# Wq times keys and values times Wo by heads of 64 rows in a cross-attention and feed-forward block

## What was changed

A and the turned VW are computed by heads: each float32 matmul takes 64 rows, even heads from partitions 0 to 63 into one PSUM bank, odd heads from 64 to 127 into another, for both sequences at once (156 columns). KB and VB lose their zero blocks. Values times Wo is computed turned (Wo times values, VWT, 256 x 1248), copied by ScalarE to SBUF, turned back by 128 x 128 transposes, and then split as before. Both products use the same banks in turn, so each Wo times values waits for the subtraction of the Wq times keys before it. The order on TensorE, ScalarE and VectorE is written anew.

```diff
-        KB = place("KB", [P, B, PAIRS, PAIRW], F32, o_xn1 + QC * XN - B * PAIRS * PAIRW * 4)
-        VB = place("VB", [P, PAIRS, B, PADW], F32, o_e)
+        KB = place("KB", [P, PAIRS, B, KEYS], F32, o_xn1 + QC * XN - HB)
+        VB = place("VB", [P, PAIRS, B, KEYS], F32, o_e)
+        VWT = place("VWT", [P, DK, B, KT * P], F32, o_e + HB + PAIRS * D * 4)
...
-        AJ = [(b, k, g) for b in range(B) for k in range(DK) for g in range(AG)]
-        A_BANK = (7, 5, 6, 4, 7, 5, 6, 4, 7, 5, 6, 4)
-        VWJ = [(b, m) for b in range(B) for m in range(0, KT, 2)]
+        AJ = [(g, k) for g in range(len(VG)) for k in range(DK)]
+        JB = [((7, 5), (6, 4))[n % 2] for n in range(len(AJ))]
+        VWJ = [(b, m) for m in range(0, KT, 2) for b in range(B)]
...
             def a_high(n):
...
+                act.wait_ge(pe_a, 2 * n + 2)
+                for s in range(2):
+                    act.activation(heads_in(A_all[:, :, 0, AJ[n][1], :], n, s), heads_out(n, s),
+                                   ACT.Copy).then_inc(a_hi, 1)
+
+            def wo_out(n):
+                act.wait_ge(pe_wv, 2 * n + 2)
+                for s in range(2):
+                    act.activation(heads_in(VWT[:, AJ[n][1], :, :], n, s), heads_out(n, s),
+                                   ACT.Copy).then_inc(wv_put, 1)
...
             def wq_times_keys(n):
...
+                elif n >= 2:
+                    pe.wait_ge(wv_put, 2 * n - 2)
+                for i in range(i0, i0 + pairs):
+                    for s in range(2):
+                        half, at = slice(HD * s, HD * s + HD), PAIRW * (i - i0)
+                        mm = pe.matmul(ps[:, JB[n][s], at:at + PAIRW], wqT[half, i, P * k:P * k + P],
+                                       KB[half, i, :, :].rearrange("p b j -> p (b j)"), start=True, stop=True)
...
+            def wo_times_values(n):
...
+                pe.wait_ge(a_lo, 2 * n + 2)
+                for i in range(i0, i0 + pairs):
+                    for s in range(2):
...
+                        mm = pe.matmul(ps[:, JB[n][s], at:at + PAIRW], Wo_s[half, i, P * k:P * k + P],
+                                       VB[half, i, :, :].rearrange("p b j -> p (b j)"), start=True, stop=True)
...
+            def turn_values(n):
...
+                pe.wait_ge(wv_put, 2 * DK * (g + 1))
...
+                elif n >= 2:
+                    pe.wait_ge(vw_lo, n - 1)
                 for r in range(2):
...
+                    for k in range(DK):
+                        at = D * r + P * k
+                        mm = pe.transpose(ps[:, VW_BANK[n], at:at + P], VWT[:, k, b, P * (m + r):P * (m + r) + P],
+                                          ident[:, :])
                 mm.then_inc(pe_vwp, 1)
...
-            for n in range(3):
-                wq_times_keys(n)
+            wq_times_keys(0)
+            wq_times_keys(1)
             queries(3)
...
+            wo_times_values(0)
+            wo_times_values(1)
             turn_x(2)
             turn_x(3)
...
+            turn_values(0)
+            turn_values(1)
+            wq_times_keys(2)
+            wq_times_keys(3)
             queries(4)
...
+            wo_times_values(2)
+            wo_times_values(3)
+            for n in range(2, 6):
+                turn_values(n)
+            wq_times_keys(4)
+            wq_times_keys(5)
             queries(5)
...
+            wo_times_values(4)
+            wo_times_values(5)
             queries(6)
+            for n in range(6, 10):
+                turn_values(n)
             for g in range(3):
                 scores(0, g)
```

More of the change, by code:

```diff
@@ L60, in flamingo_block @@
     PAIRW = 2 * KEYS
-    PADW = P + PAIRW + P
     QT = 2
@@ L122, in flamingo_block @@
         AB = DK * PACK * 4
-        Ah = [place(f"Ah{b}", [P, DK, PACK], F32R, o_a + 2 * AB * b) for b in range(B)]
-        Al = [place(f"Al{b}", [P, DK, PACK], F32R, o_a + 2 * AB * b + AB) for b in range(B)]
+        A_all = place("A_all", [P, B, 2, DK, PACK], F32R, o_a)
+        Ah, Al = ([A_all[:, b, a, :, :] for b in range(B)] for a in range(2))
         top[0] += 2 * AB * B
@@ L156, in flamingo_block @@
         Wkv_s = place("Wkv_s", [P, DK, 2 * INNER], F32, o_vw + 8192)
-        wqT = place("wqT", [P, PAIRS, D], F32, o_vw + 3 * 8192)
-        ksq = place("ksq", [KEYS, B, INNER], F32, o_vw + 4 * 8192)
+        wqT = place("wqT", [P, PAIRS, D], F32, o_vw + 4 * 8192)
+        ksq = place("ksq", [KEYS, B, INNER], F32, o_vw + 3 * 8192)
         kn = place("kn", [KEYS, B, INNER], F32, o_a)
@@ L162, in flamingo_block @@
         cz = place("cz", [J, B, D], F32, o_a + 2 * AB + 4096)
-        KB = place("KB", [P, B, PAIRS, PAIRW], F32, o_xn1 + QC * XN - B * PAIRS * PAIRW * 4)
-        assert B * PAIRS * PAIRW * 4 <= (QC - 2) * XN
-        VB = place("VB", [P, PAIRS, B, PADW], F32, o_e)
-        Wo_s = place("Wo_s", [P, PAIRS, D], F32, o_e + PAIRS * B * PADW * 4)
-        assert o_e + PAIRS * B * PADW * 4 + PAIRS * D * 4 <= o_top
+        HB = PAIRS * PAIRW * 4
+        KB = place("KB", [P, PAIRS, B, KEYS], F32, o_xn1 + QC * XN - HB)
+        assert HB <= (QC - 2) * XN
+        VB = place("VB", [P, PAIRS, B, KEYS], F32, o_e)
+        Wo_s = place("Wo_s", [P, PAIRS, D], F32, o_e + HB)
+        VWT = place("VWT", [P, DK, B, KT * P], F32, o_e + HB + PAIRS * D * 4)
+        assert o_e + HB + PAIRS * D * 4 + DK * B * KT * P * 4 <= o_top
         Wmh = place("Wmh", [P, DK, ITER], F32R, o_xn)
@@ L328, in flamingo_block @@
             sem, ("pe_v", "vb_ready", "nullv_put", "pe_vwp", "vw_hi", "vw_lo"))
+        pe_wv, wv_put = sem("pe_wv"), sem("wv_put")
         search_pe, search_dve, ck_copied, flag_ready, wc_cut = map(
@@ L345, in flamingo_block @@
         PG = [(k0, min(k0 + 4, KT)) for k0 in range(0, KT, 4)]
-        AG = len(VG)
-        AJ = [(b, k, g) for b in range(B) for k in range(DK) for g in range(AG)]
-        A_BANK = (7, 5, 6, 4, 7, 5, 6, 4, 7, 5, 6, 4)
-        VWJ = [(b, m) for b in range(B) for m in range(0, KT, 2)]
+        AJ = [(g, k) for g in range(len(VG)) for k in range(DK)]
+        JB = [((7, 5), (6, 4))[n % 2] for n in range(len(AJ))]
+        VWJ = [(b, m) for m in range(0, KT, 2) for b in range(B)]
         VW_BANK = [(2, 3)[n % 2] for n in range(len(VWJ))]
@@ L364, in hidden_bank, with heads_out, heads_in @@
             return BH[n % 2] if n < 2 * FT else BH[n % 4]
[L366 to L370, removed]
+        def heads_out(n, s):
+            pairs = VG[AJ[n][0]][1]
+            return ps[:, JB[n][s], 0:pairs * PAIRW].rearrange("p (i b j) -> p b i j", i=pairs, b=B)
+        def heads_in(tensor, n, s):
+            i0, pairs = VG[AJ[n][0]]
+            return tensor[:, :, PAIRW * i0:PAIRW * (i0 + pairs)].rearrange(
+                "p b (i s j) -> p b s i j", i=pairs, s=2)[:, :, s, :, :]
         block = es.enter_context(nc.Block())
@@ L554, in _ @@
             pool.wait_ge(pe_czT, 1)
[L555 to L558, removed]
+            pool.memset(VWT[:, :, :, PACK:], 0.0).then_inc(zeroed, 1)
             def xn_low(c):
@@ L598, in wp_low @@
                                        ALU.subtract).then_inc(wp_lo, 1)
-            pool.wait_ge(xn_lo, 1)
-            for i in range(PAIRS - 4, PAIRS, 2):
-                pool.memset(VB[:, i:i + 2, :, :], 0.0).then_inc(zeroed, 1)
             xn_low(1)
@@ L732, in values @@
                 i0, n = VG[g]
-                act.wait_ge(zeroed, 1 + (i0 + n + 1) // 2)
                 act.wait_ge(pe_v, g + 1)
[L735 to L739, removed]
+                act.activation(VB[:, i0:i0 + n, :, 0:J],
+                               ps[:, VBK[g], 0:n * B * J].rearrange("p (i b j) -> p i b j", i=n, b=B),
+                               ACT.Copy).then_inc(vb_ready, 1)
             def key_blocks(b):
-                act.wait_ge(zeroed, 1)
                 act.wait_ge(qk_ready, 1)
@@ L746, in key_blocks @@
                     act.wait_ge(pe_kT, PAIRS * b + 4 * g + 4)
[L747 to L750, removed]
+                    act.activation(KB[:, 4 * g:4 * g + 4, b, :],
+                                   ps[:, KTB[b][g], 0:4 * KEYS].rearrange("p (i j) -> p i j", i=4), ACT.Copy,
+                                   scale=qk).then_inc(kb_put, 1)
             def a_high(n):
[L753 to L757, removed]
+                act.wait_ge(pe_a, 2 * n + 2)
[7 more added lines that the diff above has]
+                                   ACT.Copy).then_inc(wv_put, 1)
             def values_out(n):
@@ L890, in _ @@
             squares(2)
-            for n in range(3):
-                a_high(n)
+            a_high(0)
             later_norm()
             first_z(1, 0, 2)
+            a_high(1)
             squares(3)
-            a_high(3)
[L897 to L905, removed]
+            wo_out(0)
+            first_z(1, 2, 4)
+            wo_out(1)
+            values_out(0)
+            values_out(1)
+            a_high(2)
+            xn_high(2)
+            a_high(3)
             query_norms(0)
-            a_high(9)
```

(130 more changed lines are left out.)

## The computation

```python
q = layer_norm(x) @ Wq                       # 256 -> 1024 = 16 heads x 64
k, v = split(layer_norm(ctx) @ Wkv)          # 77 keys, 1024 each
k, v = append_null(k, null_kv[0]), append_null(v, null_kv[1])   # 78 keys
q = l2_normalize(q) * q_scale
k = l2_normalize(k) * k_scale
attn = softmax(einsum('bhid,bhkd->bhik', q, k) * 8)
out = layer_norm(einsum('bhik,bhkd->bhid', attn, v) @ Wo)
x = x + tanh(g_xattn) * out
```

## Where the time went without the edit

| what | before |
|---|---|
| median of 3 runs | 331.99 us (331.53 to 333.49) |
| the profiled execution: time, span | 331.69 us, 329.9 us |
| PE, PEld busy | 97%, 86% |
| DVE, ACT, POOL busy | 68%, 50%, 36% |
| granted TensorE clock | 1.00 |
| chain that ended last | PE 88%, DVE 6%, ACT 3% |

### Profiler output for the unedited kernel

The page is one execution under the profiler, slowest core; times in us unless marked ns, Lnnn a source line. Parts: engine busy times, 40 slices in busy tenths (PEclk is TensorE's granted clock), DMA queues, the critical chain, the costliest instruction groups (busy, mean ns, idle before and its releaser), DMA issues.

```text
span 329.9 us, 5052 instructions
## 1 busy us (share of the span) xinstructions
PE 321.1 (97%) x1889; PEld 285.0 (86%) x1889; DVE 224.6 (68%) x513; ACT 164.5 (50%) x339; POOL 119.1 (36%) x121
## 2 busy tenths in 40 slices
PE   7989999999989999999999999999999999999995
PEld 6388998789869898989888889998889998889995
DVE  3499985465977878887688965568576675642691
ACT  2687855474453556463765644235455425542411
POOL 2531011005413642876234752250531522830121
PEclk9999999999999999999999999999999999999999
DMA  7990000070000000000000000000000019100011
GB/s 271 378 311 1 3 0 0 0 256 0 0 2 0 1 2 0 1 3 0 2 1 2 0 0 2 0 2 0 0 3 1 2 48 233 39 0 2 0 66 68
DMA packets 10004, 14.02 MB, mean 42 GB/s; under 512 B 1244, under 2 KB 8826, under 8 KB 9850
## 3 DMA queue, kind: packets, MB, share of 16 engines
q1 hardware_dynamic: 9905, 13.66, 12.8%
q0 software_dynamic: 64, 0.01, 0.0%
q10 hardware_dynamic: 8, 0.00, 0.0%
HBM read 11.58 MB, written 2.10 MB: 41 GB/s over the span
## 4 chain that ended last, share of the span: by engine, by line
PE 88%; DVE 6%; ACT 3%; DMA 1%; issue 1%; ACTq 0%; POOL 0%; POOLq 0%; DVEq 0%
PE ps L1468 19%; PE ps L1470 18%; PE ps L1469 18%; PE ps L1634 10%; PE ps L1636 5%; PE ps L1656 5%; PE ps L1605 4%; PE ps L1587 3%; DMA rows<-in_L_xattn_ln_ctx_b_dram 1%; PE ps L1556 1%; PE ps L1542 1%; PE ps L1671 1%; PE ps L1488 1%; PE ps L1824 1%; ACT ck L999 1%
## 5 line engine op out<-in xcount | busy, mean ns | idle before, releaser
L569 POOL TENSOR_TENSOR E<-E,small 128x1248 f32<-128x1248 f32 x16 | 36.4, 2274 | 85.8 <-DVE small L1155 85.8
L1634 PE MATMUL ps<-VW,ph 128*128 128x512 f32 x160 | 58.8, 403 | 1.3 <-DVE pl L1197 1.3
L831 ACT ACTIVATE ph<-ps 128x512 fp32r<-128x512 f32 (+1 forms) x48 | 23.5, 526 | 59.8 <-PE ps L1656 59.8
L1636 PE MATMUL ps<-VW,pl 128*128 128x256 f32 x160 | 44.9, 281 | 0.0
L1197 DVE TENSOR_TENSOR pl<-ps,ph 128x512 fp32r<-128x512 f32 (+1 forms) x48 | 27.4, 598 | 20.0 <-ACT ph L831 20.0
L1634 PEld LDWEIGHTS ps<-VW,ph 128*128 128x128 f32 x160 | 30.0, 188 | 8.5 <-issue 1.9
L1468 PE MATMUL ps<-Ah,xnh 128*128 128x390 f32 (+1 forms) x96 | 33.9, 353 | 0.0
L1469 PE MATMUL ps<-Al,xnh 128*128 128x390 f32 (+1 forms) x96 | 33.8, 352 | 0.0
L1470 PE MATMUL ps<-Ah,xnl 128*128 128x390 f32 (+1 forms) x96 | 33.8, 352 | 0.0
L1146 DVE TENSOR_TENSOR E<-ps,small 128x390 f32<-128x390 f32 (+1 forms) x48 | 27.0, 586 | 7.1 <-PE ps L1470 6.4
L1636 PEld LDWEIGHTS ps<-VW,pl 128*128 128x128 f32 x160 | 30.3, 189 | 0.3
(11 more groups left out here) (208 smaller groups left out, 795.5 us busy)
## 6 DMA issues: line engine op xcount, KB each, us to landing
Wkv_s<-in_L_xattn_Wkv_dram SPq DMA_DIRECT2D x2, 1024.0 KB, 6.8
resid<-in_x_dram SPq DMA_DIRECT2D x4, 512.0 KB, 7.5
w_c<-in_L_ffn_Wc_dram SPq DMA_DIRECT2D x2, 768.0 KB, 7.7
out_dram<-yo SPq DMA_DIRECT2D x3, 512.0 KB, 7.8
wq_raw<-in_L_xattn_Wq_dram SPq DMA_DIRECT2D x1, 1024.0 KB, 8.3
wqT<-in_L_xattn_WqT_dram SPq DMA_DIRECT2D x1, 1024.0 KB, 12.0
Wo_s<-in_L_xattn_Wo_dram SPq DMA_DIRECT2D x1, 1024.0 KB, 14.3
wp_raw<-in_L_ffn_Wp_dram SPq DMA_DIRECT2D x1, 1024.0 KB, 5.9
```

Of the source, the lines that this page charges most:

```text
L569: pool.tensor_tensor(E[:, t % 2, 0:PACK].rearrange("p (h j) -> p h j", h=HEADS), E[:, t % 2, 0:PACK].rearrange("p (h j) -> p h j", h=HEADS ...
L831: act.activation(ph[:, k0:k1, :], ps[:, BT[n % 2], 0:P * (k1 - k0)].rearrange("p (m t) -> p m t", t=P), ACT.Copy).then_inc(p_hi, 1)
L1634: pe.matmul(ps[:, BV, :], ph[:, m, :], VW[b][:, m, :, :].rearrange("p a c -> p (a c)"), start=m == 0, stop=False)
L1636: mm = pe.matmul(ps[:, BV, 0:D], pl[:, m, :], VWh[b][:, m, :], start=False, stop=m == KT - 1)
```

## Forecast, written ahead of the run

TensorE was taken to bound the kernel between the third query tile and the first scores. New waits of 12.9 us less 9.2 us of saved work gave 3.7 us slower, 335.5 us, range 331 to 340 us.

## On the chip

Slower: a run takes 2.7% more time than it did.

| | before | after |
|---|---|---|
| median | 331.88 us (331.53 to 333.49, 4 runs) | 340.53 us (340.39 to 341.30, 4 runs) |
| ratio, 95% interval | 1 | 1.0268 (1.0245 to 1.0291) |
| span of the profiled execution | 329.9 us | 338.9 us |
| PE, DVE, ACT, POOL busy | 97, 68, 50, 36% | 94, 67, 49, 33% |
| mean granted TensorE clock | 1.00 | 0.982 |

The kernel became 8.7 us slower, just above the range of 331 to 340 us. All of it arises between the first Wq job and the first scores (44.4 us for 35.6 us); behind them the two traces run at a constant distance: GpSimd's normalising of tile 0 starts at 74.97 us before and 83.71 us after, that of tile 15 at 259.53 and 268.31 us.

The account below looks back on a forecast made before the run.

Parts of the forecast that it names:

- TensorE bounds the stage before: Between the third query tile and the first scores, TensorE's records stand back to back, with scores beginning at 67.73 us.
- Even and odd heads overlap almost in full, 0.075 us a record: In both products by heads, 64-row records nearly fully overlap: 0.075 us each, against 0.067 us at full overlap.
- The new order costs about 12.9 us of waits: Four new TensorE waits on other engines before the first scores, together 12.9 us.
- 4 ahead of the first turns: Wo times values waits for VectorE's first subtractions, then evictions precede the first turns back: about 4 us.
- 3.5 at the fifth query tile: That tile needs x split on VectorE, ScalarE and GpSimd behind the new evictions: an estimated 3.5 us.
- 3 at the second set of turns: These turns back wait for ScalarE and VectorE, 0.60 and 0.69 us a bank: about 3 us.
- 2.4 ahead of the scores: Last four turn groups, no query tile behind them: 4.1 us of evictions against 1.7 us of turns, 2.4 us lost.
- 9.2 us of TensorE's work are saved: Between third query tile and first scores, TensorE's work falls from 23.2 to 14.0 us, saving 9.2 us.
- 3.7 us slower: Whole kernel: 12.9 us of waits less 9.2 us saved, not regained later; slower by over 1% given 0.52.
- the waits come to only 5 us, 327 us: Rival before the scores: full overlap, other engines early, waits only 5 us, kernel 327 us; faster by over 1% given 0.14.

## Review

### Why the prediction was right in its direction and short in its size

The main cause: the turned product, in the order written for it, brings 11.4 us of waits of TensorE on VectorE and ScalarE into a stage that had 0.3 us of them, and after the longer of these waits TensorE runs its next work at half its clock. With the waits filled by idle matmuls, so that the clock held, the changed kernel took 336.99 us instead of 340.53 us: 3.5 us of the 8.7 us are clock. The other 5.1 us (336.99 us against 331.88 us before; 5.3 us against 331.65 us, the kernel before measured beside it) are waits less what TensorE saves. With the longest wait shortened from 4.1 to 1.1 us as well, the kernel took 334.31 us.

- "TensorE bounds the stage before": right. It waited 0.3 us there in 50.
- "Even and odd heads overlap almost in full, 0.075 us a record": right. 16 records took 1.26 us at full clock, 0.079 us each; before, a 128-row record of the same 156 columns took 0.133 us. In the trace the records of an even and an odd head start 0.007 us apart. With all even heads first and then the odd ones 24 records took 2.23 us instead of 1.86 us. The Trainium skill, TensorEngine Tiling (Array Packing), section Key Properties, says that different tiles can load weights and multiply in parallel; the trace agrees.
- "The new order costs about 12.9 us of waits: 4 ahead of the first turns, 3.5 at the fifth query tile, 3 at the second set of turns, 2.4 ahead of the scores": right in sum, in part by luck, as the first was 1.2 us too high and the other three 0.3 to 0.6 us too low. In the kernel whose clock held, waits and fillers together took 2.8, 4.1, 3.3 and 2.9 us at these four places, 13.0 us together, read from the starts of TensorE's work (for the fifth query tile 45.39 to 49.46 us). That the split of x behind the evictions set the second one is shown: moved ahead of the value blocks, it cut that wait to 1.1 us. The Trainium skill, in the same page's section PSUM Bottleneck, warns that tiling speeds up TensorE but not the emptying of PSUM. The trace agrees: the copies and subtractions kept their sizes (0.57 us a bank for 0.53 us) and became what TensorE waits for.
- "9.2 us of TensorE's work are saved": this term of the sum was too high by 2.0 us. From the first Wq job to the scores took 40.9 us with the clock held, 27.9 us without the 13.0 us of waits, against 35.1 us of work before (35.6 us less 0.5 us of waits, read from the starts as well): 7.2 us saved. The prediction priced each record as if it stood among its like. The 40 turns back took 5.0 us for the 4.4 us priced. With Wq times keys alone by heads and no wait above 0.3 us in its order, its records fell from 8.5 to 5.25 us, but the kernel gained only 1.5 us (330.29 us, ratio 0.9960, 0.9937 to 0.9982): the 34 records of values times Wo beside the 64-row blocks took 8.1 us for 7.2 us, six of them between two such blocks 1.49 us for 1.29 us with no wait between them. The Trainium skill, TensorEngine Tiling (Array Packing), section Key Properties, says that a change of the tiling mode drains TensorE. The longer times behind a change agree with that; no run took the drain away by itself, so it is likely and not shown.
- "3.7 us slower": the step that failed was to stop at waits less savings, with every duration at the clock of before; what the waits do to the clock was put at nothing, without a reason. 13.0 us of waits less 0.5 us before and 7.2 us saved give 5.3 us; the 3.5 us of the clock were missing. They lie in the work behind three of the waits: 0.4 us behind the one ahead of the first Wo job, 1.6 us at the fifth query tile, 1.5 us at the second set of turns and the Wq job behind it. The trace after shows it directly: behind 4.0 us with almost no matmul the granted clock was 0.53 to 0.61, and query records of 0.23 us took 0.43 us. The Trainium skill, TensorE: Matmul & The Clock Gate, Part 1, tells of a gate that lets through half of the clock's pulses when TensorE has been little busy; the trace agrees, at 0.5 of full speed.
- The rival, "the waits come to only 5 us, 327 us", did not occur.

The clock was also shown away from this change. With Wq times keys alone by heads there was a single wait above 0.3 us, of 2.2 us. Behind it 14 records took 5.75 us for 3.02 us in an execution of 335.5 us, and the runs lay between 331.3 and 335.5 us. With 2.2 us of idle matmuls in that wait they lay between 331.5 and 332.4 us.

What stays open: what each wait by itself costs beyond the longest one, which alone was shortened; how much the overlap of the heads is worth in time (the kernel with the heads apart, 343.7 us, differs in clock too); and why some executions take some 2 us more at full clock (with the longest wait shortened, 336.3 us beside 334.1 us; the slower one that was profiled was 2.0 us late before the stage began).

### What to carry to other kernels

Price a new wait on TensorE twice: by its length, and by the work behind it at half clock; in the changed kernel 11.4 us of waits cost 3.5 us more in this way. When a faster matmul form makes an engine's evictions the limit, lay the chain of evictions out in time ahead of the order of matmuls, and put other TensorE work, or idle matmuls where none is left, into the gaps. A product that needs a second trip through PSUM (out, copied, turned back) pays for its copies on the other engines, which the count of matmul columns does not show.

### What the runs showed of the hardware

- One wait of 2.2 us was enough for the clock to fall to 0.5 in some executions of a kernel, with the same program at 331.3 us (mean clock 0.999) and 335.5 us (0.990). The spread of its runs was 4.2 us, and 0.9 us once the wait was filled; part of it is not clock, as one run took 333.2 us at 1.000.
- In the changed kernel the waits of 1.07 and 1.50 us ahead of the scores, with a few turns between them, left the clock at 1.00, while the wait of 1.9 us ahead of the first Wo job was followed by a clock of 0.55 (40 to 42 us).
- Matmuls of 64 rows on different halves of the array, one of each in turn, start 0.007 us apart, and the next pair 0.13 us later: a pair costs what one 128-row record does. They overlapped in part even with six records of one half ahead of the other half's in the program: 2.23 us for 24 records where the rows of 128-row records give 3.2 us.
